# Keys and values of the first block kept on chip, the first layer's dependence on W2 taken away, and W1 laid out with the model dimension's chunks innermost

## What was changed

The first block's keys and values get a buffer of their own, `stage0`, and its attention reads queries, keys and values from there; they are still stored for the later blocks, but the first block's 8 reloads are gone. Raw W1 has 5 buffers in place of 3 and its signs 8 in place of 2; the added ones lie in the space of `w2s`, so that W2's signs begin when W1 is done. In memory W1 is laid out with the 8 chunks of the model dimension innermost: VectorE sums over adjacent elements, and ScalarE reads with a stride of 8 and writes as before. The first block's first layer depends on W1 alone, and only the second half of its gelus waits for W2, whose raw buffers share the space of the second half of `g`. `plan` assumes 2.4 us for a W1 sum in place of 3.6, and 250 in place of 220 for the transfer rate.

```diff
+NWR = 5
+NWG = 8
...
         add("SP", "XL", ("XL", n), 0.1, [users[n - 3]] if n >= 3 else [], 512)
     for k in range(32):
         d = []
-        if k < 16 and k >= 3:
-            d = [("SG", k - 3), ("AB", k - 3)]
+        if NWR <= k < 16:
+            d = [("SG", k - NWR), ("AB", k - NWR)]
         elif k >= 18:
             d = [("SG", k - 2), ("AB", k - 2)]
         add("SP", "WL", ("WL", k), 0.1, d, 1024)
     for pi in range(NP * NW):
         w = pi // NP
         d = [("KS", w, pi % NP // 4)]
-        if pi >= 2:
+        if pi >= NP + 2:
             d.append(("A", last[pi - 2]))
-        add("SP", "KL", ("QL", pi), 0.1, d, 264)
+        if w:
+            add("SP", "KL", ("QL", pi), 0.1, d, 264)
...
-            [("PA_", t)] + ([("KS", t // 4 - 1, 0), ("KS", t // 4 - 1, 1)] if t >= 4 else []))
+            [("PA_", t)] + ([("KS", t // 4 - 1, 0), ("KS", t // 4 - 1, 1)] if t >= 8 else []))
...
-        add("ACT", "SG", ("SG", k), 1.95, [("WL", k)] + ([("W1S", k - 2)] if 2 <= k < 16 else []))
+        d = [("WL", k)]
+        if NWG <= k < 16:
+            d.append(("W1S", k - NWG))
+        elif k >= 24:
+            d.append(("W1S", k - 16))
+        elif k >= 16:
+            d.append(("AB", 15))
+        add("ACT", "SG", ("SG", k), 1.95, d)
         if k < 16:
-            add("DVE", "W", ("AB", k), 3.6, [("WL", k)] + ([("PA", k // 2 - 2)] if k >= 4 else []))
+            add("DVE", "W", ("AB", k), 2.4, [("WL", k)] + ([("PA", k // 2 - 2)] if k >= 4 else []))
             add("POOL", "W1S", ("W1S", k), 0.8, [("SG", k)], 256)
             if k % 2:
                 add("PE", "PA", ("PA", k // 2), 2.0, [("AB", k), ("AB", k - 1)])
         else:
-            add("DVE", "W", ("AB", k), 3.5, [("WL", k)] + ([("PA", 7)] if k == 17 else [])
-                + ([("W1S", 14), ("W1S", 15)] if k == 18 else []))
+            add("DVE", "W", ("AB", k), 3.5, [("WL", k)] + ([("PA", 7)] if k == 17 else []))
...
-        d = [("QL", pi)] if n is None else [("KL", n)]
+        d = [("KL", n)] if n is not None else [("QL", pi)] if w else [("KE", 3)]
...
-                if w == 0:
-                    d += [("EA", k) for k in range(8)]
...
-                d += [("AB", 31), ("SG", 31)]
+                d += [("KS", min(1, NW - 1), 1)]
+                if b >= 2:
+                    d += [("AB", 31), ("SG", 31)]
...
+                            if ev[1] == 0:
+                                dep[ev] += [("EA", ev[2] // 4), ("SG", 15), ("AB", 15)]
...
-                    pipe = max(pipe, end + 1.5) + kb[tok] / 220.0
+                    pipe = max(pipe, end + 1.5) + kb[tok] / 250.0
...
-    w1_in = nc.dram_tensor("w1_in", [16, P, 2, 8, P], F32, kind="ExternalInput").ap()
+    w1_in = nc.dram_tensor("w1_in", [16, P, 2, P, 8], F32, kind="ExternalInput").ap()
...
+    o_w2 = pos[0]
...
+    at("room", [P, 32], F32)
...
-    w1raw = [at(f"w1raw{i}", [P, 2, 8, P], F32, o_hb + 8192 * i) for i in range(3)]
-    w2raw = [at(f"w2raw{i}", [P, 2, D], F32, o_g + 16384 + 8192 * i) for i in range(2)]
-    w1g = [at(f"w1g{i}", [P, 2, D], F8, o_o2 + 2048 * i) for i in range(2)]
+    stage0 = at("stage0", [P, NP, PIECE], BF16, o_g)
+    w2raw = [at(f"w2raw{i}", [P, 2, D], F32, o_g + 2 * NP * PIECE + 8192 * i) for i in range(2)]
+    w1raw = [at(f"w1raw{i}", [P, 2, P, 8], F32, o_hb + 8192 * i) for i in range(3)]
+    w1raw += [at(f"w1raw{i + 3}", [P, 2, P, 8], F32, o_w2 + 8192 * i) for i in range(NWR - 3)]
+    w1g = [at(f"w1g{i}", [P, 2, D], F8, o_w2 + 16384 + 2048 * i) for i in range(NWG)]
...
+    def query_of(i):
+        s = steps[i]
+        return qs[s[1] % 2] if s[0] else stage0[:, s[1], :]
+
     def c0_of(i):
         s = steps[i]
         return 128 * s[3] if s[2] == s[0] else 0
 
+    def stage_of(v):
+        return stage if v else stage0
+
     def piece_of(i):
         s = steps[i]
+        if s[0] == 0:
+            return stage0[:, s[1], :]
         return qs[(NP * s[0] + s[1]) % 2] if s[4] is None else kv[s[4] % NKV]
...
-                        if 3 <= k < 16:
-                            e.wait_ge(s_sg, k - 2)
-                            e.wait_ge(s_ab, k - 2)
+                        if NWR <= k < 16:
+                            e.wait_ge(s_sg, k - NWR + 1)
+                            e.wait_ge(s_ab, k - NWR + 1)
                         elif k >= 18:
                             e.wait_ge(s_sg, k - 1)
                             e.wait_ge(s_ab, k - 1)
                         if k < 16:
-                            e.dma_start(out=w1raw[k % 3], in_=w1_in[k]).then_inc(s_w1l[k % 3], 16)
+                            e.dma_start(out=w1raw[k % NWR], in_=w1_in[k]
+                                        ).then_inc(s_w1l[k % NWR], 16)
...
-                        if pi >= 2:
+                        if pi >= NP + 2:
...
-                            if k >= 2:
-                                e.wait_ge(s_w1s[k % 2], 16 * (k // 2))
-                            e.activation(w1g[k % 2], w1raw[k % 3].rearrange("p k c h -> p k (c h)"),
+                            if k >= NWG:
+                                e.wait_ge(s_w1s[k % NWG], 16 * (k // NWG))
+                            e.activation(w1g[k % NWG].rearrange("p k (c h) -> p k c h", c=8),
+                                         w1raw[k % NWR].rearrange("p k h c -> p k c h"),
                                          AF.Sign, saturate=False)._wait_ge(
-                                s_w1l[k % 3], 16 * (k // 3 + 1)).then_inc(s_sg, 1)
+                                s_w1l[k % NWR], 16 * (k // NWR + 1)).then_inc(s_sg, 1)
                         else:
                             j = k - 16
+                            if j == 0:
+                                e.wait_ge(s_sg, 16)
+                                e.wait_ge(s_ab, 16)
+                            if j >= 8:
+                                e.wait_ge(s_w1s[j - 8], 32)
...
-                                e.wait_ge(s_ab, 32)
+                                for h in range(2):
+                                    e.wait_ge(s_kst[h], 16 * min(2, NW))
+                        if w == 0 and b == 2:
+                            e.wait_ge(s_ab, 32)
+                            e.wait_ge(s_sg, 32)
...
-                                                in_=w1raw[k % 3].rearrange("p k c h -> p k h c"),
+                                                in_=w1raw[k % NWR],
...
-                            if j == 2:
-                                e.wait_ge(s_w1s[0], 128)
-                                e.wait_ge(s_w1s[1], 128)
...
                         if u == 0:
                             e.wait_ge(s_bias, 32)
                             e.wait_ge(s_sg, 16)
+                            e.wait_ge(s_ab, 16)
...
-                            e.wait_ge(s_q[pi % 2], 16 * (pi // 2 + 1))
+                            if w:
+                                e.wait_ge(s_q[pi % 2], 16 * ((pi - NP) // 2 + 1))
+                            elif p == 0:
+                                e.wait_ge(s_ffev, ffno[("TR", 3)] + 1)
...
-                                          qs[pi % 2][r, c0:512], start=True, stop=True)
+                                          query_of(i)[r, c0:512], start=True, stop=True)
...
-    w1t = np.asarray(w1, f).reshape(16, 2, P, 8, P).transpose(0, 4, 1, 3, 2)
+    w1t = np.asarray(w1, f).reshape(16, 2, P, 8, P).transpose(0, 4, 1, 2, 3)
```

More of the change, by code:

```diff
@@ L423, in build_program @@
         s_raw = sems("x_tile_loaded", 3)
-        s_w1l = sems("w1_raw_loaded", 3)
+        s_w1l = sems("w1_raw_loaded", NWR)
         s_w2l = sems("w2_raw_loaded", 2)
@@ L428, in build_program @@
         s_ab2 = sem("w2_partial_sum")
-        s_w1s = sems("w1_signs_stored", 2)
+        s_w1s = sems("w1_signs_stored", NWG)
         s_w1r = sems("w1_signs_loaded", NW1)
@@ L500, in _ @@
                         if n < 16:
-                            e.wait_ge(s_w1s[n % 2], 16 * (n // 2 + 1))
+                            e.wait_ge(s_w1s[n % NWG], 16 * (n // NWG + 1))
                         if n >= NW1:
@@ L519, in _ @@
                 e.memset(onesf, 1.0).then_inc(s_init, 1)
+                e.memset(stage0[:, :, 512:PIECE], 1.0).then_inc(s_init, 1)
                 e.memset(stage[:, :, 512:PIECE], 1.0).then_inc(s_init, 1)
                 n_ve = 0
-                e.wait_ge(s_init, 7)
+                e.wait_ge(s_init, 8)
                 for tok in order["POOL"]:
@@ L535, in _ @@
                         e.dma_start(out=kv_scr[4 * h:4 * h + 4, w].rearrange("a p c -> p a c"),
-                                    in_=stage[:, 4 * h:4 * h + 4, :]).then_inc(s_kst[h], 16)
+                                    in_=stage_of(w)[:, 4 * h:4 * h + 4, :]).then_inc(s_kst[h], 16)
                     elif tok[0] == "W1S":
@@ L539, in _ @@
                         e.wait_ge(s_sg, k + 1)
-                        e.dma_start(out=w1_scr[k], in_=w1g[k % 2]
-                                    ).then_inc(s_w1s[k % 2], 16)
```

(14 more changed lines are left out.)

## The computation

```python
def _layernorm(x, axis=-1, eps=1e-5):
    m = jnp.mean(x, axis=axis, keepdims=True)
    v = jnp.var(x, axis=axis, keepdims=True)
    return (x - m) / jnp.sqrt(v + eps)
...
    # x: (8, 4096, 1024) f32; w1: (4096, 1024); w2: (1024, 4096)
    def _L0_attn_ref(x):                       # 16 heads of 64
        qkv = x.reshape(B, S, H, hd).transpose(0, 2, 1, 3)
        q = k = v = qkv
        w = jnp.einsum('bhqd,bhkd->bhqk', q, k) / jnp.sqrt(jnp.asarray(hd, x.dtype))
        w = jnp.where(causal[None, None, :, :], w, mask_value)
        w = jax.nn.softmax(w, axis=-1)
        out = jnp.einsum('bhqk,bhkd->bhqd', w, v)
        return out.transpose(0, 2, 1, 3).reshape(B, S, D)
...
        def _binarize(w):
            alpha = jax.lax.stop_gradient(jnp.mean(jnp.abs(w), axis=1, keepdims=True))
            bw = alpha * jnp.sign(w)
            return w + jax.lax.stop_gradient(bw - w)
        h = jnp.einsum('bsd,hd->bsh', x, _binarize(w1)) + b1
        h = jax.nn.gelu(h, approximate=False)
        out = jnp.einsum('bsh,dh->bsd', h, _binarize(w2)) + b2
...
    x = x + _layernorm(_L0_attn_ref(_layernorm(x, axis=-1)), axis=-1)
    x = x + _layernorm(_L0_ffn_ref(_layernorm(x, axis=-1), w1, b1, w2, b2), axis=-1)
```

## Where the time went without the edit

| | |
|---|---|
| median of 3 runs | 1941.0 us (1939.4 to 1945.95) |
| profiled execution | 1935.7 us, span of its slowest core 1933.9 us |
| TensorE busy | 1660.7 us (86%), mean granted clock 0.951 |
| ScalarE busy | 1275.6 us (66%) |
| VectorE busy | 898.0 us (46%) |
| transfers | mean 112 GB/s over the span |
| W1 pieces (`w1raw`) | loads issued from 3.6 to 133.7 us |
| W2 pieces (`w2raw`) | loads issued from 134.1 to 234.1 us |
| last `xn` of the first block | 257.86 us |
| first matmul of the second layer | 326.5 us |

### One profiled run, no edit

One profiled execution on the slowest core, in us unless ns is written; L12 is line 12 of the kernel. 1 busy time (PEld: TensorE's weight loads), 2 busy tenths in 40 slices (PEclk: granted clock), 3 DMA queues, 4 the chain that ended last, 5 costly groups with the idle time before them and its releaser, 6 DMA issues.

```text
span 1933.9 us, 36456 instructions; the slowest of 8 cores (1915.8 to 1933.9 us)
## 1 busy us (share of the span) xinstructions
PE 1660.7 (86%) x15315; PEld 799.3 (41%) x15428; DVE 898.0 (46%) x1561; ACT 1275.6 (66%) x1300; POOL 170.6 (9%) x331
## 2 busy tenths in 40 slices
PE   1325779999999999999999899899899998995896
PEld 1213334444444444444444444444444443443342
DVE  7558985543483328432483322823125431224433
ACT  2337822258808884688849888789888988885110
POOL 3100021100120003000120000300001100001000
PEclk9998589999999999999999999899999999998898
DMA  9976634322433423335333422553132432221100
GB/s 263 249 223 213 240 116 115 108 89 87 136 105 96 113 83 122 102 95 105 97 124 110 120 79 73 160 137 93 53 92 91 125 90 71 72 89 50 51 20 40
DMA packets 84417, 217.54 MB, mean 112 GB/s; under 512 B 9376, under 2 KB 9376, under 8 KB 80160
## 3 DMA queue, kind: packets, MB, share of 16 engines
q1 hardware_dynamic: 74016, 177.32, 30.8%
q0 software_dynamic: 10240, 37.88, 6.6%
HBM read 177.29 MB, written 37.88 MB: 111 GB/s over the span
## 4 chain that ended last, share of the span: by engine, by line
PE 70%; ACT 11%; DVE 9%; DMA 5%; issue 4%; POOL 1%; SPq 0%; DVEq 0%; POOLq 0%; ACTq 0%
PE ps_f L887 22%; PE ps_f L872 19%; PE ps_sc L833 15%; PE ps_av L851 14%; ACT pt L570 5%; ACT g L583 3%; DMA kv_scr<-stage 2%; DMA w_scr<-w1g 2%; ACT L583 1%; DVE red L630 1%; DVE acc_t L646 1%; ACT L570 1%; DVE bna L595 1%; DVE bnb L595 1%; DMA raw<-x_in 1%
## 5 line engine op out<-in xcount | busy, mean ns | idle before, releaser
L570 ACT ACTIVATE pt<-ps_sc 128x1024 bf16<-128x1024 f32 (+3 forms) x1152 | 1032.0, 950 | 369.0 <-PE ps_sc L833 355.1
L887 PE MATMUL ps_f<-w2s,g 128*128 128x512 fp8e4 x2048 | 504.2, 386 | 25.2 <-ACT g L583 21.7
L872 PE MATMUL ps_f<-xn2t,w1r 128*128 128x512 bf16 x1935 | 473.9, 384 | 19.4 <-DVE xn2t L722 6.1
L736 DVE TENSOR_SCALAR hbuf<-ps_f,alpha,b 128x512 f32<-128x512 f32 x256 | 206.2, 807 | 393.0 <-PE ps_f L872 392.6
L833 PE MATMUL ps_sc<-qs,kv 64*128 64x512 bf16 x1792 | 316.3, 396 | 12.9 <-ACT pt L570 5.0
L851 PE MATMUL ps_av<-kv,pt 128*128 128x65 bf16 x7168 | 314.8, 196 | 12.9 <-ACT pt L570 11.8
L851 PEld LDWEIGHTS ps_av<-kv,pt 128*128 128x128 bf16 x7168 | 254.0, 98 | 135.3 <-issue 111.5
L872 PEld LDWEIGHTS ps_f<-xn2t,w1r 128*128 128x128 fp8e4 x2048 | 185.8, 99 | 212.8 <-issue 31.6
L887 PEld LDWEIGHTS ps_f<-w2s,g 128*128 128x128 bf16 x2048 | 182.0, 99 | 207.6 <-issue 39.4
L583 ACT ACTIVATE g<-hbuf 128x2048 bf16<-128x2048 f32 x64 | 119.6, 1904 | 130.5 <-DVE hbuf L736 130.2
L750 DVE TENSOR_TENSOR o<-ps_f,a2b 128x512 f32<-128x512 f32 x64 | 44.1, 689 | 303.5 <-PE ps_f L887 303.2
(11 more groups left out here) (58 smaller groups left out, 908.7 us busy)
## 6 DMA issues: line engine op xcount, KB each, us to landing
kv<-kv_scr SPq DMA_DIRECT2D x224, 258.0 KB, 2.8
raw<-x_in SPq DMA_DIRECT2D x64, 512.0 KB, 4.5
w1r<-w_scr SPq DMA_DIRECT2D x128, 256.0 KB, 2.6
kv_scr<-stage POOLq DMA_DIRECT2D x16, 1032.0 KB, 11.0
qs<-kv_scr SPq DMA_DIRECT2D x64, 258.0 KB, 3.5
w1raw<-w_in SPq DMA_DIRECT2D x16, 1024.0 KB, 11.3
w2raw<-w_in SPq DMA_DIRECT2D x16, 1024.0 KB, 6.2
out<-o POOLq DMA_DIRECT2D x32, 512.0 KB, 4.2
```

The costliest lines, as they stand in the source:

```text
L570: e.activation(pt[i % NPT][:, :, c0:], src[:, :, c0:], AF.Exp, bias=-SHIFT, scale=0.125)._wait_ge(s_sc, i + 1).then_inc(s_exp, 1)
L736: e.tensor_scalar(out=hbuf[:, u % NHB, :], in0=ff[n % 2], scalar1=alpha1[:, hc:hc + 1], scalar2=b1[:, hc:hc + 1], op0=ALU.mult, op1=ALU.ad ...
L872: mm = e.matmul(ff[n % 2], w1r[m % NW1][:, hc % 2, P * c:P * (c + 1)], xn2t[:, c, :], start=(c == 0), stop=(c == 7))
L887: mm = e.matmul(ff[n % 2], g[:, hc, P * t:P * (t + 1)], w2s[:, hc, 512 * dh:512 * (dh + 1)], start=(hc == 0), stop=(hc == 31))
```

## Timing with the edit

The edit saved 2.9% of the run time.

The changed kernel takes 1883.96 us, median of 4 runs (1879.13 to 1887.58), against 1940.2 us (1934.24 to 1945.95, 4 runs) for the kernel before. The ratio is 0.9709, with a 95% interval of 0.9669 to 0.9749: 56 us faster. The profiled execution took 1886.86 us, with a span of 1885.3 us on its slowest core and a mean granted clock of 0.939.

A forecast was written before the change was run, and what follows sets the result against it. The bound was when the first block's feed-forward work starts: second layer at 255 to 265 us against 326.5, gross 61 to 71 us, some given back, 60 taken: 1941 - 60 = 1881 us, range 1850 to 1915.

The forecast's parts named there:

- The frame of the sum: From 300 to 1600 us TensorE is busy 1232 of 1300 us, so an earlier start should simply shift that work.
- Traffic as the bound on W2: First 250 us: 57 MB at 230 GB/s, which would take 219 us at 263 GB/s; W2 complete near 235 us.
- The time given back: At the start, some of 61 to 71 us gross returns: second block's attention shares VectorE with first layer's evictions.
- The 21 us of VectorE from the layout: In W1's sums at the start, contiguous reading saves 16 x (3.60 - 2.31) = 21 us of VectorE.
- The way to a slower kernel: Strided W1 sign costs ScalarE 1.3 us each, engines wait on each other, lower clock adds: 1950 us, chance 0.04.

## Looking back

### Why the prediction was right

The forecast was 1881 us, between 1850 and 1915 us, and faster with a chance of 0.92. The kernel took 1884.0 us against 1940.2.

**Main cause.** The first block's attention no longer waits for its keys, values and queries to go to memory and come back, and with that the first block's normalization and first layer move ahead of W2's sums in the engines' fixed order. The first layer started at 141.7 us in place of 261.4, the second at 265.2 in place of 326.5. With everything else of the change kept and the reload alone put back (with the wait for the store that it needs) the first attention result came at 104.8 us in place of 50.8, the first layer at 258.4, and the kernel took 1949 us, so the whole gain went. With the copy on chip, the split of the gelus (only their second half waits for W2) and the plan's transfer rate put into the kernel before, and its buffers and layout left, it took 1895.8 us against 1941.3 on the same chip: 46 of the 56 us. The copy wasn't put into the kernel before by itself.

**The frame of the sum was right.** It said that from 300 us on TensorE is full, so an earlier start only shifts the rest. That stretch is unchanged (1233 of 1300 us busy, 1232 before). The start of the second layer had been put at 255 to 265 us and came at 265.2. That is 61 us earlier; the spans of the two profiled executions differ by 49 us and the medians by 56, against the 60 forecast.

**Traffic as the bound on W2: the time was right, the reason isn't shown.** The prediction took transfers as what limits W2 and put it complete near 235 us; its last sum started at 239.3. It used 263 GB/s as the best rate and about 59 MB; the first 50 us ran at 298 GB/s, and 248 GB/s over 250 us are 62 MB. Both terms were low and offset each other, which is luck. The transfer engines were busy 0.93 of the first 239 us, yet on the chain of waits from 150 to 240 us only 15.6 us are waits for pieces of W2; the rest is work of the engines in their fixed order, the first layer's and attention's among it.

**The time given back had the wrong reason.** The prediction took off 1 to 11 us because the second block's attention would fall behind while sharing VectorE with the first layer's evictions. It didn't: the value matmuls of two blocks, 576 of them, were done by the second layer's start in both kernels. What came back lies behind that start: from there to the end the slowest core took 1620.1 us after and 1607.4 before, and each of the eight cores took 3 to 18 us more than it had before. About half of the slowest cores' 13 us is seen in the first 50 us, where TensorE was busy 40.6 us against 46.8; the store of the third block and its reload stand on the chain there with 10.8 and 11.2 us, against 9.7 and 6.1 before. The other half isn't located.

**The 21 us of VectorE from the layout were real on VectorE and worth nothing.** A W1 sum fell from 3.60 to 2.28 us, as forecast from W2's sum. But with the old layout in the changed kernel the time was 1877.7 us, 6 us lower and not higher. VectorE had the room (busy 193 of the first 250 us), and what sets the first layer's start is transfers: it begins 10 us after W2's second sum, which VectorE's order puts ahead of the first block's last normalization and whose piece took 38.2 us to land. With the old layout it was 13 us behind that sum. The prediction listed the saving beside the other causes and so gave it a share that it doesn't have.

**The way to a slower kernel came true in its first half only.** The forecast feared that the strided sign would cost ScalarE some 1.3 us each and upset the fixed order. It cost 2.0 us each (3.92 against 1.91). With the sign reading and writing adjacent elements, which leaves out the rearrangement into chunks, the kernel took 1886.0 us: no difference. The shorter signs waited 60.5 us for W1's transfers in place of 32.3. The lower clock came too (0.78 over the first 250 us, 0.87 before), mostly where TensorE had little to do: from 80 to 130 us it was 0.52, with TensorE busy 14 of 50 us.

**What the other parts are worth.** Holding all gelus of the first block behind W2 cost about 16 us (1900.3 us), since 18 of the first layer's 32 units (a unit is 8 matmuls) then came after W2's last sum began, in place of 2. The added W1 buffers are worth some 18 to 24 us: 1895.8 us without them and 1877.7 with them at the old layout, on different chips; as ratios to the kernel before on the same chip 0.978 and 0.966. The parts don't add up to the total: without the copy the rest together gained nothing. The 65 us between that kernel and the changed one likely overstate what the reload cost in the kernel before: with the added buffers W1's pieces took 31.2 us to land in place of 10.7, the reloads 19.4 in place of 9.3, and the first attention result came at 104.8 us, against 80.6 in the kernel before. Of these 65 us, 25 came back (1923.7 us, one run) when W2's sums were held behind the first block's normalization by order alone.

### What to carry to other kernels

When a start-up chain holds back an engine that is full afterwards, estimate the time by when that engine's first blocked work can begin, and price a change by how far it moves that moment, not by the engine time it saves. A short wait early on (a store and a reload behind bulk weight loads) can be worth far more than its length where instruction order is fixed from a simulated plan, in part because it decides which of two long streams goes first; check the order as well as the durations. A cheaper read on one engine is worth nothing if the stretch waits for transfers, and a layout that helps one engine should be priced on every engine that reads the buffer.

### What the runs showed of the hardware

**Strides on ScalarE and VectorE.** ScalarE's sign of 128x2048 f32 took 3.92 us with elements read 32 bytes apart and 1.91 us with adjacent ones, 2.05 times as long. VectorE's sum of as many inputs took 3.60 us where eight inputs 512 bytes apart go into one output, and 2.28 us adjacent. W2's sum alternates between two rows 4 KB apart and took 2.31 us. The Trainium skill, "SBUF — State Buffer", section "Door 1: The DMA port swizzle (why `[64,N]` ≈ `[32,N]`)", says that memory on the chip is read in lines of 16 bytes, that at least two accesses in a line are needed for full rate, and that each access that crosses to a new line pays. The first two measurements agree. The third doesn't fit: if the two rows are read in turn, each access goes to another line than the one before, and almost nothing is paid (2.31 us against 2.28); the measurement decides.

**The granted clock at the start.** Windows of the changed kernel:

```profile
40.00:50.00 10.00, 6.75 (x60) 4.53 (x56) 7.96 (x11) 9.38 (x8) 2.38 (x4) 0.88 1.05 303
50.00:60.00 10.00, 4.69 (x36) 3.29 (x36) 5.52 (x14) 8.91 (x7) 0.88 (x2) 0.50 0.97 231
...
130.00:140.00 10.00, 0.47 (x5) 0.47 (x6) 7.63 (x10) 1.91 (x1) 0.79 (x2) 0.50 0.95 276
140.00:150.00 10.00, 8.85 (x50) 3.17 (x49) 6.80 (x15) 2.60 (x4) 2.10 (x4) 0.67 0.96 315
150.00:160.00 10.00, 9.58 (x82) 4.36 (x78) 8.33 (x6) 9.52 (x9) 0.00 (x0) 1.00 0.64 170
```

The columns are busy us of TensorE, its weight loads, VectorE, ScalarE and GpSimd, then granted clock, transfer share and GB/s. The clock fell to 0.50, the 1.2 GHz level, after TensorE had begun attention (busy 6.75 of 10 us). It was 0.52 on average from 80 to 130 us, with TensorE busy 14 of 50, and came back to 1.00 when the first layer kept it busy (8.85 and 9.58 of 10 us). In the kernel before it stayed at 1.00 for the first 150 us, with TensorE busy 20.4 of the 50 us from 50 to 100; what made it fall so early in the changed kernel isn't shown.

**Small transfers among bulk loads.** With five buffers for W1's pieces of 1 MB a reload of 258 KB for the first block landed 19.4 us after its issue in the median. In the kernel before, with three buffers, it was 9.3 us, and 3.5 us over all reloads of that kernel. The two kernels differ in more than the buffers, so their share isn't shown.
